# P transposed by DMA instead of TensorE, and P xn evicted by VectorE through eight staging buffers

**Profiler page.** How to read it: one execution, slowest core, us unless ns; L and a number is a source line. 1 busy time by engine, 2 the same in 40 slices (tenths; PEclk the granted TensorE clock), 3 DMA queues, 4 the chain that set the end, 5 groups by cost and what they waited for, 6 DMA issues and landing times.

```text
span 1477.2 us, 18665 instructions; the slowest of 8 cores (1460.8 to 1477.2 us)
## 1 busy us (share of the span) xinstructions
PE 1406.3 (95%) x6945; PEld 672.5 (46%) x6945; DVE 633.7 (43%) x822; ACT 541.5 (37%) x603; POOL 149.2 (10%) x136
## 2 busy tenths in 40 slices
PE   5899999999999699999959899999999999999998
PEld 2344444454444244444424545544455444444443
DVE  0027875676754357565634234224422111062333
ACT  0227873546468447454210400500142100253333
POOL 3000001011011234451510000000000000000000
PEclk9999999999999899999979999999999999999999
DMA  9998988788877948797589544776559998178742
GB/s 192 164 223 208 227 228 262 237 263 263 278 255 268 328 143 268 269 294 262 182 281 338 195 130 136 264 266 169 177 185 311 325 328 318 74 237 269 243 163 86
DMA packets 94680, 343.82 MB, mean 233 GB/s; under 512 B 7776, under 2 KB 49024, under 8 KB 69376
## 3 DMA queue, kind: packets, MB, share of 16 engines
q1 hardware_dynamic: 33552, 248.72, 52.4%
q0 software_dynamic: 13888, 56.14, 14.9%
q10 hardware_dynamic: 47152, 37.77, 8.1%
HBM read 269.75 MB, written 78.66 MB: 236 GB/s over the span
## 4 chain that ended last, share of the span: by engine, by line
PE 72%; DMA 16%; ACT 6%; DVE 3%; issue 2%; ACTq 1%; POOL 0%; DVEq 0%; SPq 0%; POOLq 0%
PE pspool L451 16%; PE pspool L480 15%; PE pspool L427 15%; PE pspool L355 14%; DMA ny_d<-NYS 6%; PE pspool L335 6%; PE pspool L379 4%; DMA xn_d<-XN 4%; DMA WK<-wk 2%; ACT XN L527 2%; DMA QBo<-q_d 2%; DMA NK<-nk_d 1%; ACT XN L518 1%; ACT XN L514 1%; PE pspool L402 1%
## 5 line engine op out<-in xcount | busy, mean ns | idle before, releaser
L355 PE MATMUL pspool<-XC,M 128*128 128x512 bf16 x1024 | 226.0, 379 | 0.0
L480 PE MATMUL pspool<-WV,PXB 128*128 128x512 bf16 x1024 | 221.2, 379 | 0.9 <-ACT PXS L662 0.9
L427 PE MATMUL pspool<-KR,QBe 128*128 128x512 bf16 (+1 forms) x928 | 192.1, 370 | 7.0 <-DMA KR<-xcT_d 7.0
L335 PE MATMUL pspool<-WK,WQ 128*128 128x512 bf16 x896 | 193.9, 379 | 2.6 <-ACT M L538 2.6
L480 PEld LDWEIGHTS pspool<-WV,PXB 128*128 128x128 bf16 x1024 | 100.1, 98 | 121.9 <-issue 1.3
L355 PEld LDWEIGHTS pspool<-XC,M 128*128 128x128 bf16 x1024 | 100.2, 98 | 114.7 <-issue 0.5
L451 PE MATMUL pspool<-PTb,XR 128*128 128x512 bf16 (+3 forms) x768 | 147.5, 352 | 0.0
L427 PEld LDWEIGHTS pspool<-KR,QBe 128*128 128x128 bf16 x928 | 91.4, 99 | 107.0 <-issue 7.4
L335 PEld LDWEIGHTS pspool<-WK,WQ 128*128 128x128 bf16 x896 | 87.7, 98 | 108.6 <-issue 3.3
L642 ACT ACTIVATE PB<-SRall,TMP,SQ 128x1024 bf16<-128x1024 f32 (+3 forms) x40 | 44.4, 1109 | 215.5 <-DVE TMP L886 202.6
L662 ACT ACTIVATE PXS<-pspool 128x512 bf16<-128x512 f32 x64 | 38.1, 596 | 206.1 <-PE pspool L451 201.9
(11 more groups left out here) (123 smaller groups left out, 1430.3 us busy)
## 6 DMA issues: line engine op xcount, KB each, us to landing
KR<-xcT_d SPq DMA_DIRECT2D x20, 2048.0 KB, 11.0
RG<-xo SPq DMA_DIRECT2D x16, 1024.0 KB, 9.4
xn_d<-XN ACTq DMA_DIRECT2D x32, 512.0 KB, 11.4
RG<-xoT SPq DMA_DIRECT2D x16, 1024.0 KB, 6.8
FR<-fker SPq DMA_DIRECT2D x16, 1024.0 KB, 9.8
RG<-xe SPq DMA_DIRECT2D x16, 1024.0 KB, 7.2
RG<-xeT SPq DMA_DIRECT2D x16, 1024.0 KB, 11.3
WS<-wv SPq DMA_DIRECT2D x16, 1024.0 KB, 15.9
```

The lines of the kernel that those rows point to most:

```text
L335: i = p.matmul(bank(b), w, WK[:, h, c, 512 * n:512 * n + 512], start=(c == 0), stop=(c == 15))
L355: i = p.matmul(bank(b), Mt[k // 8][:, k % 8, c, :], XC[n % 2][:, c, :], start=(c == 0), stop=(c == 15))
L427: i = p.matmul(o, QB[g][:, c, 128 * t:128 * t + 128], mv, start=(c == 0), stop=(c == 15))
L480: j = p.matmul(bank(x % 8), PXB[g % 2][:, c, 128 * t:128 * t + 128], WV[:, k, c, :], start=(c == 0), stop=(c == 15))
```

**Timings so far.**

| what | value |
|---|---|
| time, median of 3 runs | 1475.92 us (1471.78 to 1476.48) |
| profiled execution | 1478.73 us; span of its slowest core 1477.2 us |
| busy: TensorE, VectorE, ScalarE, GpSimd | 1406.3, 633.7, 541.5, 149.2 us |
| ScalarE, eviction of P xn to PXS, 64 times | 38.1 us, 596 ns each |
| stores of P xn on ScalarE's queue, 128 KB each | 7.3 us from issue to landing |
| 740 to 780 us: TensorE busy, granted clock, DMA share | 22.10 of 40 us, 0.74, 0.92 |
| 1060 to 1100 and 1100 to 1140 us: DMA share | 0.63 and 0.79 |
| 1140 to 1180 us: DMA share | 1.00 |

**Computes.**

```
xn = layernorm(x)                                   # x: (4, 4096, 2048) f32
K, Q, V = xn @ Wk.T, xn @ Wq.T, xn @ Wv.T
P = softmax(causal(Q @ K.T / sqrt(2048)))
attn = round(1e4 * (P @ V)) / 1e4
ffn = fake_quant(relu(fake_quant(xn) @ fake_quant(kernel) + fake_quant(bias)))
out = x + attn + ffn
```

**Change tried.** TensorE's transposes and VectorE's copies out of PSUM go. After each exp piece ScalarE's queue issues a DMA transpose from PB into PT (two for pieces of six blocks), and a piece's buffer is free again when its transpose has landed. VectorE evicts P xn into eight staging tiles, GpSimd's queue stores them, and the casts of Wv stand at fixed places between these evictions, with four Wv staging tiles. The second query block is loaded in halves, each as soon as its part of U is free, and ahead of the loads it stood behind. VectorE rounds weight columns 11 to 15 as it scales them, where ScalarE rounded them in a pass of its own; the first feed-forward units wait for the evictions of their own banks.

```diff
+def piece_parts(g, t, j):
+
+    sl = piece_slots(g, t, j)
+    if sl == [0, 2]:
+        return [(0, 2, 2)]
+    if len(sl) == 6:
+        return [(0, 1, 4), (4, 2, 2)]
+    return [(0, 1, len(sl))]
+
+
+def pb_parts(b, g):
+
+    return sum(len(piece_parts(h, t, j)) for h in range(g + 1) for q, (t, j) in enumerate(pieces(h)) if (P_BASE[h] + q) % 4 == b)
...
-WV_BUF = [2, 2, 2, 2, 2, 0, 1, 2, 0, 1, 2, 0, 1, 2, 0, 1]
+
+WV_CAST = {(2, 4): (0,), (2, 8): (1,), (2, 11): (2,), (2, 14): (3,), (3, 1): (4,), (3, 4): (5, 6), (3, 6): (7, 8),
+           (3, 8): (9, 10), (3, 10): (11,), (3, 12): (12,), (3, 14): (13, 14), (3, 15): (15,)}
+WV_BUF = [3, 3, 3, 3, 3, 0, 1, 2, 0, 1, 2, 0, 1, 2, 0, 1]
...
-        PXS = [at(f"PXS{i}", 192 + i, [512], BF16) for i in range(4)]
+        PXS = [at(f"PXS{i}", 192 + i, [512], BF16) for i in range(8)]
...
-        WS = [at(f"WS{i}", o, [E]) for i, o in enumerate((112, 120, 196))]
+        WS = [at(f"WS{i}", o, [E]) for i, o in enumerate((112, 120, 136, 144))]
...
-                        p.wait_ge(s_qe, 64)
                         p.wait_ge(s_nx, 16)
+                    if 1 <= x <= 4:
+                        p.wait_ge(s_qe, 60 + x)
...
-                    if i % 4 == 0 and k == (1 if i == 0 else 3):
+                    if (i, k) in ((0, 1), (5, 0), (9, 0), (13, 0)):
...
-                def transpose_piece(g, q):
-                    t, j = pieces(g)[q]
-                    x = P_BASE[g] + q
-                    p.wait_ge(s_ex, x + 1)
-                    if x >= 2:
-                        p.wait_ge(s_te, x - 1)
-                    else:
-                        p.wait_ge(s_u, 64)
-                    if x == 0:
-                        p.wait_ge(s_idb, 16)
-                    w = len(piece_slots(g, t, j))
-                    for m in range(w):
-                        i = p.transpose(psBf[:, 1024 * (4 + x % 2) + 128 * m:1024 * (4 + x % 2) + 128 * m + 128],
-                                        PB[x % 4][:, 128 * m:128 * m + 128], identb)
-                    i.then_inc(s_tp, 1)
...
-                    p.wait_ge(s_te, P_BASE[g + 1])
+                    for b in range(4):
+                        p.wait_ge(s_pt[b], 16 * pb_parts(b, g))
...
-                        if k % 4 == 1 and u > 1:
+                        if k % 4 == 1 and 1 < u < 48:
                             nk_round(u // 4 - 1)
...
-                        a.wait_ge(s_tp, x - 3)
+                        n = sum(len(piece_parts(h, tt, jj)) for h in range(g + 1) for r, (tt, jj) in enumerate(pieces(h))
+                                if (P_BASE[h] + r) % 4 == x % 4 and P_BASE[h] + r < x)
+                        a.wait_ge(s_pt[x % 4], 16 * n)
                     o = 256 * sr_off(g, t) + 1024 * j
                     a.activation(PB[x % 4][:, 0:w], SRall[:, o:o + w], AF.Exp, bias=TMP[:, 28 + t:29 + t],
                                  scale=SQ[:, i:i + 1], accum_out=LP[:, i, j:j + 1]).then_inc(s_ex, 1)
+                    a.wait_ge(s_ex, x + 1)
+                    if q == 0:
+                        a.wait_ge(s_s, S_BASE[g + 1])
+                    if g == 1 and q == 0:
+                        for b in range(2):
+                            a.wait_ge(s_nyst[b], 128)
+                            a.wait_ge(s_xos[b], 256)
+                    m = 0
+                    for first, step, n in piece_parts(g, t, j):
+                        k = 8 * j + first
+                        a.dma_start_transpose(out=PT[g % 2][:, k:k + step * (n - 1) + 1:step, 128 * t:128 * t + 128],
+                                              in_=PB[x % 4][:, 128 * m:128 * m + 128 * n]).then_inc(s_pt[x % 4], 16)
+                        m += n
...
-                        a.wait_ge(s_px, x + 1)
-                        if x >= 4:
-                            a.wait_ge(s_pst[x % 4], 16 * (x // 4))
-                        else:
-                            a.wait_ge(s_xst[0], 256)
-                            a.wait_ge(s_xst[1], 256)
-                        a.activation(PXS[x % 4], bank(6 + x % 2), AF.Copy).then_inc(s_pe, 1)
-                        a.wait_ge(s_pe, x + 1)
-                        a.dma_start(out=pxT_d[g][:, u, :], in_=PXS[x % 4]).then_inc(s_pst[x % 4], 16)
...
-                    v.tensor_tensor(x, x, row, op=ALU.mult).then_inc(s_kq, 1)
+                    if z < 11:
+                        v.tensor_tensor(x, x, row, op=ALU.mult).then_inc(s_kq, 1)
+                    else:
+                        v.wait_ge(s_nk, z)
+                        v.wait_ge(s_nkst[z % 2], 16 * (z // 2))
+                        v.tensor_tensor(NKS[z % 2], FR[FB[z]].rearrange("p (f c) -> p c f", c=16),
+                                        bank(7)[:, 128:256].rearrange("p (o f) -> p o f", o=1).to_broadcast([128, 16, 128]),
+                                        op=ALU.mult).then_inc(s_nk, 1)
...
+                    if g > 0:
+                        v.wait_ge(s_ex, P_BASE[g])
...
+                def px_evict(x):
+                    v.wait_ge(s_px, x + 1)
+                    if x >= 8:
+                        v.wait_ge(s_pst[x % 8], 16 * (x // 8))
+                    else:
+                        v.wait_ge(s_xst[0], 256)
+                        v.wait_ge(s_xst[1], 256)
+                    v.tensor_copy(PXS[x % 8], bank(6 + x % 2)).then_inc(s_pe, 1)
...
-                for g in range(3):
-                    for q in range(len(pieces(g + 1))):
-                        pt_evict(g + 1, q)
-                        if g == 2 and q >= 8 and q % 2 == 0:
-                            wv_cast(q // 2 - 4)
-                    row_sums(g + 1)
+                for g in range(4):
+                    for u in range(16):
+                        px_evict(16 * g + u)
+                        for j in WV_CAST.get((g, u), ()):
+                            wv_cast(j)
+                    if g < 3:
+                        row_sums(g + 1)
...
+                for x in range(64):
+                    g.wait_ge(s_pe, x + 1)
+                    g.dma_start(out=pxT_d[x // 16][:, x % 16, :], in_=PXS[x % 8]).then_inc(s_pst[x % 8], 16)
...
-                    elif h == 1:
-                        sp.wait_ge(s_ny, 16)
-                    else:
+                    elif h >= 2:
                         sp.wait_ge(s_s, S_BASE[1] if h == 2 else S_BASE[3])
-                    sp.dma_start(out=QB[h], in_=q_d[h]).then_inc(s_ql[h], 16)
+                    if h != 1:
+                        sp.dma_start(out=QB[h], in_=q_d[h]).then_inc(s_ql[h], 16)
+                    else:
+                        for j in range(2):
+                            sp.wait_ge(s_ny, 15 + j)
+                            sp.dma_start(out=QB[1][:, 8 * j:8 * j + 8, :], in_=q_d[1][:, 8 * j:8 * j + 8, :]).then_inc(s_ql[1], 16)
...
-                        sp.wait_ge(s_s, S_BASE[4])
+                        sp.wait_ge(s_wvc, 5)
```

More of the change, by code:

```diff
@@ L261, in build_nc @@
         s_s, s_sr, s_nb, s_ex, s_l = sem("score_units"), sem("scores_evicted"), sem("row_max_done"), sem("exp_done"), sem("row_sums_done")
-        s_tp, s_te = sem("p_transposed"), sem("pt_evicted")
-        s_px, s_pe, s_pst = sem("px_units"), sem("px_evicted"), sems("px_stored", 4)
-        s_wvl, s_wvc, s_pxl = sems("wv_loaded", 3), sem("wv_cast"), sems("pxb_loaded", 2)
+        s_pt = sems("p_transposed_from", 4)
+        s_px, s_pe, s_pst = sem("px_units"), sem("px_evicted"), sems("px_stored", 8)
+        s_wvl, s_wvc, s_pxl = sems("wv_loaded", 4), sem("wv_cast"), sems("pxb_loaded", 2)
         s_xl, s_o, s_v, s_vm = sems("x4_loaded", 3), sem("o_units"), sem("v_evicted"), sem("v_rounded")
@@ L274, in fk_transpose @@
                     if z > 0:
-                        p.wait_ge(s_kq, z)
+                        p.wait_ge(s_kq if z <= 11 else s_nk, z)
                     p.transpose(bank(7)[:, 0:128], CM, identf).then_inc(s_ct, 1)
@@ L296, in spread_other_mu @@
                     else:
-                        p.wait_ge(s_kq, 16)
+                        p.wait_ge(s_nk, 16)
                     for t in range(4):
@@ L387, in _ @@
                         p.transpose(bank(7)[0:32, 0:128], RC, identf).then_inc(s_rt, 1)
-                def transpose_piece(g, q):
-                    t, j = pieces(g)[q]
-                    x = P_BASE[g] + q
-                    p.wait_ge(s_ex, x + 1)
-                    if x >= 2:
-                        p.wait_ge(s_te, x - 1)
-                    else:
-                        p.wait_ge(s_u, 64)
-                    if x == 0:
-                        p.wait_ge(s_idb, 16)
-                    w = len(piece_slots(g, t, j))
-                    for m in range(w):
-                        i = p.transpose(psBf[:, 1024 * (4 + x % 2) + 128 * m:1024 * (4 + x % 2) + 128 * m + 128],
-                                        PB[x % 4][:, 128 * m:128 * m + 128], identb)
-                    i.then_inc(s_tp, 1)
                 def scores(g):
-                    p.wait_ge(s_ql[g], 16)
```

(74 more changed lines are left out.)

**Forecast.** The prediction took TensorE to bound the kernel where the change acts; gains of 15 + 6 + 4 + 7 = 32 us, less 6 us for later loads, gave 1475.9 - 32 + 6 = 1450 us, 8 times in 10 within 1434 to 1482.

**Outcome.** Slower: a run takes 9.3% more time than it did.

The changed kernel takes 1609.6 us against 1475.9 us, 134 us more; the ratio is 1.0931, with a 95% interval of 1.0888 to 1.0973. In some executions the cores of one die run at a lower clock and the time is longer; all ratios, and averages over cores, leave these out, while the times given are medians of all runs, so that a ratio is not exactly the quotient of two of them. The cores now differ by almost 100 us where they lay within 17, which already points away from a fixed amount of extra work.

The account below looks back on a forecast made before the run.

Parts of the forecast that it names:

- TensorE bounds the attention part: Attention part: TensorE busy in every slice except the two around the first score groups, so its work and waits count.
- 272 transposes hold it for 15 us: TensorE's transposes of P: eight hold 0.45 us in the chain, so removing all 272 gives the path back 15 us.
- VectorE has room for the evictions of P xn: P xn: VectorE loses the evictions of P transposed, takes 64 evictions (38.1 us on ScalarE), each needed only a unit later.
- The 17 us of waits that were to come back: TensorE's waits expected back: 6 us at the second query block, 4 in P xn of group 0, 7 at the feed-forward head.
- 6 for the second query block: Second query block's load: about 6 of 10.9 us of wait back, its first half beginning one tile earlier.
- 4 for the stores of P xn: P xn of group 0: 4 of 5.3 us of wait back, with eight staging buffers instead of four.
- 7 at the head of the feed-forward product: Feed-forward head: about 7 of 8.3 and 5.2 us back, from VectorE's one-pass rounding and first units waiting for one bank each.
- The 6 us for the transposes as transfers: Price of moving 8.9 MB by DMA: 6 us lost to later loads of keys, xn and Wv.
- The other side of the forecast: Transposes serial at 7 to 10 us, last group 45 us late, about 1490 us; slower by over 0.3% had chance 0.18.

**Why the prediction was wrong.**

The main cause of the measured 134 us: the DMA transposes of P run at the same time as the loads of keys, xn and Wv, and the two slow each other down. The transposes bring 8.9 MB in packets of 256 bytes, whose times add to 191 us of all 16 DMA engines, 0.084 us a packet (0.023 us in a stretch with no load moving, 0.61 us in one of the worst beside loads), where packets of the same engine overlap. Their instructions held ScalarE, which also computes the next exp, for 246 us in the last two groups. Three runs bear this out, each changed in one step of the changed kernel (1609.6 us). With plain copies of the same blocks, P left untransposed, the packets took 41 us of all engines, ScalarE was held for 73 us, and the kernel ran in 1470.5 us. With the loads held back until the transposes of the last three groups had landed, these took 49 us, each landed in 3.1 us instead of 12.0 to 23.9 (medians), and the kernel ran in 1522.1 us. With the transposes on TensorE again it ran in 1467.6 us. The kernel before took 1469.9 us beside these three.

Point by point:

- That TensorE bounds the attention part, and that 272 transposes hold it for 15 us: borne out. With the transposes left out and only VectorE's copies in their place the kernel took 1451.8 us, 1.1% or 16 us below the one with TensorE's transposes. The intervals allow about 9 to 24 us, so this does not tell the 15 us of the chain (0.45 us for eight transposes) from the 21.5 us of their records.
- That VectorE has room for the evictions of P xn: right where the transposes are on TensorE. With all the rest of the change kept, waits for these evictions are 1.6 us on the slowest core and up to 3.9 on others, against 5.2 to 7.6 with four buffers on ScalarE. In the changed kernel itself they are 10.4 us.
- The 17 us of waits that were to come back (6 for the second query block, 4 for the stores of P xn, 7 at the head of the feed-forward product): mis-sized. With the transposes on TensorE and the rest of the change kept, about 5 us did (ratio 0.9969). On the slowest cores the query block's wait fell by 2.3 us and not 6: its two halves each took 22 us to land, while keys and xn were loading. The head of the feed-forward product gave 4.4 and not 7. And 5.1 us of new waits for xn arose, since a Wv load waits for a cast at a fixed place on VectorE and the xn load stands behind it in the same queue. The average core did gain 14 us (1460.9 to 1446.8); the sum was close for it and too high for the slowest core, which sets the time. Why that one gained less is open.
- The 6 us for the transposes as transfers: this is the step that failed. The prediction said that no row shows their price, and still gave a likely case a price near that of ordinary transfers; it priced 8.9 MB on engines that were 63 to 79% busy. What the runs showed in its place is an interaction: the price depends on what else moves. The difference between transposes (1.0931 times the time before) and plain copies of the same blocks (1.0005) is 9.3%, some 137 us.
- The other side of the forecast, transposes one after another at 7 to 10 us and the last group 45 us late, giving 1490 us: the right place and the right chain (exp behind its transpose, four P buffers, then P xn), and mis-sized. The medians to landing were 12.0 and 23.9 us, the longest 57.8; the last group's 16 pieces took 164 us instead of 120, and TensorE stood still for 58.0 us before its last P xn instead of 45. It also counted only the last group. The stretch before it, P xn of group 1 and the scores of group 3, grew by 63 us as well, in two ways that were not drawn: TensorE waited 33.1 us for xn loads, which the transposes of group 2 slowed, and 22.1 us for score evictions, since VectorE takes the row sums of group 2 ahead of them and these need its last exp. And the 1490 us lay outside the range that was given, 1434 to 1482 us.
- Not counted at all: a transpose can hold ScalarE itself. Its instruction took 1.2 us in the quiet and up to 22.3 us beside loads, and the next exp stands behind it. More P buffers would not change that order; no run tried them.
- A smaller part is the clock. Over 900 to 1020 us and 1115 to 1277 us the granted clock was 0.78 and 0.75, and it fell to 0.50, the lower level of 1.2 GHz, in stretches in which TensorE stood still. The matmuls of P xn took 254.6 us busy, against 243.5, 11 us more. The rows show the clock low where TensorE waits, so this is most likely a consequence of the stalls.

The Trainium skill, in Advanced Engine Details and Errata, section X-Bar Transpose (TRN2), says that "TRN2 transpose DMAs are as fast as regular DMAs" and expects 350 to 400 GB/s. With no load moving this trace had 0.59 MB in 5 us at a share of 68.3%, or 173 GB/s of busy engines; plain copies took 41 us of all engines where transposes with the loads held back took 49. Taken as "near plain copies of the same packets" the sentence agrees, its bandwidth does not, and beside loads the measurement decides against it: 191 us.

The Trainium skill, in DMA: Bandwidth & Descriptors, section Rules for kernel authors, says that a transpose next to ordinary DMAs needs nothing, in a row on corrupted data. Nothing here speaks against that row; but in time there was a price, as some 83 us (5.6%) came back when the loads were kept away.

**What to carry to other kernels.**

Before work is moved from a busy engine to DMA transposes, look at what the loads do in the stretch where they would run: here the same transposes landed in 3 us with the loads held back, and beside loads of 1 to 2 MB in 12 and 24 us by their medians and 58 at most, and they dragged the loads down with them. If they are used, give them windows without loads; here even that left the kernel 3.7% slower than TensorE's transposes did before the change, since the held loads came late. Issuing them from an engine whose next instruction is not on the path is worth a try that was not made here. Compare all cores too: a change can help the average core by 14 us and the slowest by 5. A price that no row shows deserves a wide range or a small measurement of its own, and every consumer of the moved step must be walked through, row sums and the next group's evictions too.

**What the runs showed of the hardware that was not expected.**

- DMA transposes between SBUF tiles and ordinary loads slow each other: a packet of 256 bytes lasted 0.023 us in the quiet, 0.084 us on average over 740 to 1400 us, and 0.61 us in one of the worst stretches, where the loads moved 39 GB/s instead of 297. In other stretches loads at 320 GB/s and transpose packets at 0.018 us went side by side, and what tips it over is open. No run looked into the DMA engine, and none tried the transposes beside loads of another form or destination.
- A DMA transpose's instruction held its engine's queue for 1.2 us at least and for up to 22.3 us beside loads (28.5 us on another core); a plain copy's for 0.60 us, with single cases up to 20.8.
- Eight cores with the same program came to 1510 to 1608 us in one execution of the changed kernel, and to 1434.8 to 1466.7 us with the transposes on TensorE: what the meeting of transposes and loads costs varies from core to core.
